# A two-block network on one core: the work around the first attention in another order

## What was changed

The matrix work is the same. It changes the following:

- In the start of a sequence the gates are transposed, and their rows copied, before the down projections of expert pairs 2 and 3. The first chunk's scores wait for five key and query copies instead of six; the sixth copy is awaited later, and ScalarE copies projection 6 before `gates_t`. The fifth down projection (`experts_down(4)`) is issued before the state update of chunk 0.
- In the last chunk (c = 7) the turns of pairs 0 and 1 come before the values projection, and `queries_keys(0)` of block 1 comes after it. The two banks of `queries_keys(0)` and `(1)` are swapped.
- `chunk_turn(6)` comes after `queries_keys(2)`.
- The last chunk's output is normalised and given gamma and beta by two VectorE instructions, with GpSimd computing only the inverse root. `finish_chunk` is split: `project_gated` (product of output and gate) and the rest, which chunks 5 and 6 run later.
- In the tail, `finish2(4)` and `finish2(5)` come before the top values, `finish2(6)` between the top values and their indices, and `finish2(7)` after.

```diff
-    qk_banks = (1, 2, 4, 5, 6, 7)
+    qk_banks = (2, 1, 4, 5, 6, 7)
...
# GpSimd
+                    norm_rstd(NC - 1)
                     rstd2(2, NC - 2, NC - 1)
-                    norm_affine(NC - 1)
                     rstd2(3, NC - 1, NC)
...
# ScalarE
-                        act.wait_ge(s["top_ok"], at("top_ok"))
+                        act.wait_ge(s["top_ok"], at("top_ok", -NC))
...
-                    experts_relu(2)
-                    experts_relu(3)
                     for b in range(NG):
                         act.wait_ge(s["gtp_ok"], at("gtp_ok", b + 1))
                         nc.scalar.copy(gate_rows[:, b * 512:(b + 1) * 512], bank[gate_banks[b]][32:64, :]).then_inc(s["gx_ok"], 1)
+                    experts_relu(2)
+                    experts_relu(3)
...
+                    first_queries_keys(6)
                     for b in range(NG):
                         nc.scalar.copy(gates_t[:, 4 * b:4 * b + 4, :], bank[gate_banks[b]][:].rearrange("p (c t) -> p c t", t=P))\
                           .then_inc(s["gt_ok"], 1)
-                    first_queries_keys(6)
                     first_queries_keys(7)
...
# VectorE
                     for c in range(NC):
                         for j in range(3):
                             causal_scores(c, j)
+                        if c + 1 == NC:
+                            normalise_output(c - 1)
...
                         else:
 
+                            finish_chunk(c - 2)
                             dve.wait_ge(s["rs2"], at("rs2", 2))
...
-                        if c:
-                            finish_chunk(c - 1)
                         if c + 1 < NC:
+                            if c:
+                                project_gated(c - 1)
+                            if 0 < c < NC - 2:
+                                finish_chunk(c - 1)
                             middle_state(c + 1)
-                        else:
-                            experts_gate(c)
-                        normalise_output(c)
-                        if c + 1 == NC:
-                            dve.wait_ge(s["rs2"], at("rs2", 3))
-                            normalise2(NC - 2)
-
+                            if c < NC - 2:
+                                normalise_output(c)
+
+                    last_chunk = NC - 1
+                    dve.wait_ge(s["ost_ok"], at("ost_ok", 2 * NC))
+                    nc.vector.scalar_tensor_tensor(o_norm[:], o_tok[:], o_mom[:, 0:1], bc_gamma[:], ALU.subtract, ALU.mult)\
+                      .then_inc(s["onorm_ok"], 1)
+                    project_gated(last_chunk - 1)
+                    dve.wait_ge(s["onorm_ok"], at("onorm_ok", NC))
+                    dve.wait_ge(s["ors_ok"], at("ors_ok", NC))
+                    nc.vector.scalar_tensor_tensor(o_norm[:], o_norm[:], o_rstd[:], bc_beta[:], ALU.mult, ALU.add)\
+                      .then_inc(s["obet_ok"], 1)
+                    gated_output(last_chunk)
+                    finish_chunk(last_chunk - 1)
+                    experts_gate(last_chunk)
...
                     head_gate(dve, 3)
+                    finish2(4)
+                    finish2(5)
                     head_top(dve)
-                    for c in range(4, NC):
-                        finish2(c)
+                    finish2(6)
+                    head_index(dve)
+                    finish2(7)
...
# TensorE
                     first_queries_keys(4)
                     first_queries_keys(5)
-                    experts_down(2)
-                    experts_down(3)
                     pe.wait_ge(s["gates_ok"], at("gates_ok", 7))
                     pe.wait_ge(s["hr_ok"], at("hr_ok", 2))
                     for b in range(NG):
                         for j in range(4):
                             mm = nc.tensor.transpose(bank[gate_banks[b]][:, j * P:(j + 1) * P], gates[:, 4 * b + j, :], ident[:])
                         mm.then_inc(s["gtp_ok"], 1)
+                    experts_down(2)
+                    experts_down(3)
...
                         if c == 0:
-                            pe.wait_ge(s["qk_ok"], at("qk_ok", 6))
+                            pe.wait_ge(s["qk_ok"], at("qk_ok", 5))
...
                         parity_scores(c)
+                        if c + 1 == NC:
+                            pe.wait_ge(s["f1_ok"], at("f1_ok", c))
+                            pair_turn(0)
+                            pe.wait_ge(s["ktok_ok"], at("ktok_ok", c))
+                            pe.wait_ge(s["f2_ok"], at("f2_ok", c - 1))
+                            pair_turn(1)
...
                         else:
-                            pe.wait_ge(s["f1_ok"], at("f1_ok", c))
-                            pair_turn(0)
-                            pe.wait_ge(s["ktok_ok"], at("ktok_ok", c))
-                            pe.wait_ge(s["f2_ok"], at("f2_ok", c - 1))
-                            pair_turn(1)
+                            queries_keys(0)
+                        if c == 0:
+                            pe.wait_ge(s["qk_ok"], at("qk_ok", 6))
...
                         if c:
                             output_turn(c - 1)
+                        else:
+                            experts_down(4)
...
-                        if c < 4:
+                        if 0 < c < 4:
                             experts_down(4 + c)
...
                     pair_turn(2)
-                    queries_keys(0)
-                    pe.wait_ge(s["sg_ok"], at("sg_ok", NC))
-                    chunk_turn(6)
                     queries_keys(1)
                     output_turn(NC - 1)
                     output_project(NC - 1)
                     queries_keys(2)
+                    pe.wait_ge(s["sg_ok"], at("sg_ok", NC))
+                    chunk_turn(6)
```

More of the change, by code:

```diff
@@ L309, in build_program @@
             (6, "qk_ok qkp_ok qk2p_ok"),
[L310 to L314, removed]
+            (7, "end_ok ogam_ok ktok_ok gates_ok ssum_ok kp_ok ds_ok"),
+            (8, "qx_ok hm_ok ove_ok ors_ok obet_ok hr_ok din_ok dout_ok dst_ok tg_ok tf_ok ots_ok "
+             "yt_ok qk2_ok oc_ok o2t_ok tf2_ok gsel smid_ok vt_ok sg_ok f1_ok state_ok o1_ok "
+             "onorm_ok y_ok f2_ok x_ok xn2_ok rden_ok o2_ok s2_ok nxn_ok f3_ok f4_ok y2_ok hp_ok "
+             "cum_ok vg_ok f_ok ot_ok otok_ok ytp_ok s_ok pv_ok xp_ok o2tp_ok s2p_ok ftp_ok"),
             (16, "sq_ok relu_ok sqh_ok ost_ok st2 sql_ok nst_ok h2p_ok pj_ok x_in"),
@@ L469, in head_top, with head_index @@
         nc.vector.tensor_sub(gdiff[:], top[:, :, 1], top[:, :, 0]).then_inc(s["top_ok"], 1)
+    def head_index(dve):
         for c in range(NC):
@@ L748, in parity_queries, with norm_rstd @@
                           .then_inc(s["qx_ok"], 1)
-                    def norm_affine(c):
+                    def norm_rstd(c):
                         pool.wait_ge(s["ost_ok"], at("ost_ok", 2 * c + 2))
@@ L758, in norm_affine @@
                           .then_inc(s["ors_ok"], 1)
+                    def norm_affine(c):
+                        norm_rstd(c)
                         pool.wait_ge(s["onorm_ok"], at("onorm_ok", c + 1))
@@ L917, in _, with queries_keys @@
                           .then_inc(s["gt_ok"], 1)
-                    first_queries_keys(6)
                     first_queries_keys(7)
+                    def queries_keys(n):
+                        g, kind = n // 3, n % 3
+                        act.wait_ge(s["qk2p_ok"], at("qk2p_ok", n + 1))
+                        cols = slice(g * 512, (g + 1) * 512)
+                        if kind < 2:
+                            nc.scalar.activation(q2[:, kind, cols], bank[qk_banks[n]][:], ACT.Identity,
+                                                 bias=b_q2[:, kind:kind + 1]).then_inc(s["qk2_ok"], 1)
+                        else:
+                            for h in range(2):
+                                nc.scalar.activation(kt[:, h, cols], bank[qk_banks[n]][:], ACT.Identity,
+                                                     bias=b_k2m[:, h:h + 1], scale=par_mask[:, h:h + 1])\
+                                  .then_inc(s["qk2_ok"], 1)
                     for c in range(NC):
+                        if c + 1 == NC:
+                            pair_turned(0)
+                            pair_turned(1)
                         act.wait_ge(s["vg_ok"], at("vg_ok", c + 1))
@@ L932, in _ @@
                         else:
-                            pair_turned(0)
-                            pair_turned(1)
+                            queries_keys(0)
                         def experts_gate():
@@ L977, in _ @@
                     pair_turned(2)
-                    queries_keys(0)
-                    chunk_turned(6)
                     queries_keys(1)
@@ L982, in _ @@
                     queries_keys(2)
+                    chunk_turned(6)
                     low_rank(0)
@@ L1167, in gated_output @@
                             dve.wait_ge(s["ytp_ok"], at("ytp_ok", c))
```

(47 more changed lines are left out.)

## The computation

```python
# block 0: gated linear attention, 16 heads of 16, and 8 experts of width 64, top two
q, k, v = xn @ Wq, xn @ Wk, xn @ Wv
gk = log_sigmoid(xn @ Wgk1 @ Wgk2 + bgk2) / 16
state = state * exp(gk)[..., None] + v[..., None] * k[..., None, :]   # one step a token
out = einsum('bhvk,bhk->bhv', state, q)
out = (out - mean) / sqrt(var + 1e-5) * gamma + beta
s = (out * silu(xn @ Wg)) @ Wout
top_k_logits, top_k_idx = top_k(xn @ w_gate, 3)          # the first two are used
gates = scatter(softmax(top two))
f = sum_e gates[e] * 0.5 * (relu(xn @ Wd[e] + bd[e]) @ Wu[e] + bu[e])
x = x + s * silu(f);  xn = layernorm(x)
# block 1: attention in a window of 64 tokens (16 query heads, 2 key heads),
#          and a ternary ffn of width 1024 with squared relu and a low-rank part
```

## The kernel as it stood

| | value |
|---|---|
| time, median of 3 | 3718.62 us (3715.4 to 3726.18) |
| time of the profiled execution | 3713.08 us |
| span of the profiled execution | 3711.4 us |
| granted TensorE clock, mean | 0.994 |
| TensorE (PE) busy | 3420.2 us, 92% |
| VectorE (DVE) busy | 2515.5 us, 68% |
| ScalarE (ACT) busy | 1928.1 us, 52% |
| GpSimd (POOL) busy | 1279.9 us, 34% |

### One profiled run, no edit

One profiled execution on the slowest core, in us unless ns is written; L12 is line 12 of the kernel. 1 busy time (PEld: TensorE's weight loads), 2 busy tenths in 40 slices (PEclk: granted clock), 3 DMA queues, 4 the chain that ended last, 5 costly groups with the idle time before them and its releaser, 6 DMA issues. The chain is left out here.

```text
span 3711.4 us, 89270 instructions
## 1 busy us (share of the span) xinstructions
PE 3420.2 (92%) x34684; PEld 2299.6 (62%) x34684; DVE 2515.5 (68%) x6040; ACT 1928.1 (52%) x4295; POOL 1279.9 (34%) x1489
## 2 busy tenths in 40 slices
PE   3999999999999999999989999999999999999998
PEld 2666666666666666666656666666666666666666
DVE  4666776667677666677656776677666767676667
ACT  2365462645636465463644636546364563646546
POOL 3523324232342423325223251332424234242332
PEclk9999999999999999999999999999999999999999
DMA  3101010010100101001010010101001010010100
GB/s 86 24 14 46 2 39 20 14 46 2 47 13 18 42 14 35 13 24 35 14 36 13 24 35 14 47 2 38 21 15 45 2 47 13 18 42 14 35 13 24
DMA packets 91022, 97.16 MB, mean 26 GB/s; under 512 B 19824, under 2 KB 73696, under 8 KB 90592
## 3 DMA queue, kind: packets, MB, share of 16 engines
q1 hardware_dynamic: 90592, 91.35, 9.1%
HBM read 74.01 MB, written 17.30 MB: 25 GB/s over the span
## 5 line engine op out<-in xcount | busy, mean ns | idle before, releaser
L827 POOL TENSOR_TENSOR qx<-qx 128x512 f32<-128x512 f32 x256 | 278.1, 1091 | 680.3 <-ACT qx L1074 679.4
L1322 DVE TENSOR_REDUCE row_max<-bank 128x4 f32<-128x384 f32 x512 | 271.9, 549 | 134.7 <-PE bank L1694 134.2
L1202 DVE TENSOR_TENSOR am<-bank,causal 128x512 f32<-128x512 f32 x512 | 327.2, 680 | 43.2 <-PE bank L1543 43.2
L1397 DVE TENSOR_TENSOR sq_lo<-qx,sq_hi 128x512 fp32r<-128x512 f32 x256 | 208.0, 813 | 198.4 <-ACT sq_hi L1053 197.9
L925 ACT ACTIVATE tanh_g<-bank 128x256 f32<-128x256 f32 x128 | 49.1, 383 | 468.4 <-PE bank L1432 468.4
L1432 PE MATMUL bank<-w_vg,xt 128*128 128x512 f32 x512 | 253.9, 618 | 0.0
L821 POOL TENSOR_TENSOR xl<-xt,xh 128x1024 fp32r<-128x1024 f32 x32 | 75.3, 2354 | 469.2 <-DVE xh L1368 469.2
L1473 PE MATMUL bank<-xt,w_down 128*128 128x512 f32 x512 | 235.5, 592 | 0.0
L1810 PE MATMUL bank<-sq_hi,pj_t 128*128 128x512 f32 x512 | 214.7, 419 | 16.4 <-DVE sq_lo L1397 9.9
L1329 DVE TENSOR_TENSOR am<-bank,row_max 128x384 f32<-128x384 f32 x384 | 214.0, 557 | 13.1
L744 POOL TENSOR_TENSOR qx<-qt,par_mask 128x512 f32<-128x512 f32 x128 | 139.2, 1088 | 194.9 <-ACT qt L447 155.4
(11 more groups left out here) (258 smaller groups left out, 8709.1 us busy)
## 6 DMA issues: line engine op xcount, KB each, us to landing
g_wide<-gate_rows SPq DMA_DIRECT2D x64, 512.0 KB, 6.5
qt<-in_L_attn_x SPq DMA_DIRECT2D x136, 128.0 KB, 2.3
x<-in_L_attn_x SPq DMA_DIRECT2D x128, 128.0 KB, 2.2
out<-x SPq DMA_DIRECT2D x128, 128.0 KB, 1.7
x<-in_L_ffn_w_fc SPq DMA_DIRECT2D x1, 1024.0 KB, 5.6
attn<-in_L_ffn_w_proj SPq DMA_DIRECT2D x1, 1024.0 KB, 7.9
w_up<-in_L_ffn_Wu SPq DMA_DIRECT2D x1, 512.0 KB, 5.8
w_down<-in_L_ffn_Wd SPq DMA_DIRECT2D x2, 256.0 KB, 3.5
```

The source lines that it names most:

```text
L827: nc.gpsimd.tensor_tensor(sq[:, n % 3, :], relu[:, n % 3, :], relu[:, n % 3, :], ALU.mult)\
L1202: nc.vector.tensor_tensor(am_tiles[:, :, j], bank[3 + j][:].rearrange("p (f e t) -> p f e t", f=2, e=2), causal[:].unsqueeze(1).unsqueeze( ...
L1322: nc.vector.tensor_reduce(row_max[:, j, :], scored, AX.X, ALU.max, negate=(j == 0))\
L1397: nc.vector.tensor_tensor(sq_lo[:, n % 3, :], sq[:, n % 3, :], sq_hi[:, n % 3, :].bitcast(F32), ALU.subtract)\
```

## Expected

TensorE, busy 92% of the span, was taken as the bound, so removed waits count: start and tail 3.5 us plus end 2.8 make 6.3 a sequence, about 100 for 16, plus a little for the clock: 3615 us, range 3585 to 3645.

## On the chip

The changed kernel takes 3584.32 us (median of 4, 3583.81 to 3585.05); the kernel before, measured with it, takes 3719.7 us (median of 4, 3715.4 to 3726.18). The two profiled executions are 3711.4 and 3582.8 us long, 128.6 us apart.

A forecast was written before the change was run, and what follows sets the result against it.

The forecast's parts named there:

- The new wait of 0.9 us ahead of the cumulative sum: Start of a sequence: with the gates' turning moved away, the relu of expert pair 3 shows as a 0.9 us wait.
- The start and tail: Start of a sequence and the tail's two waits, new relu wait included: 3.5 us gained a sequence.
- Waiting for one key copy fewer: Start of a sequence: waiting for one key copy fewer gives 1.1 us.
- the earlier fifth down projection: Start of a sequence: the earlier down projection gives 0.65 us, of which 0.35 is taken back for a late state.
- The end: End of the first attention, last chunk: 2.8 us gained a sequence after deductions for a bank wait and y's copy.
- Filling the wait on the last chunk's masked scores with a query projection: Last chunk: the 1.9 us projection fills most of the 2.3 us wait; VectorE's earlier masked scores give about 0.4 more.
- The 1.3 us wait on chunk 6: End of the first attention: turning chunk 6 later removes this 1.3 us wait.
- The second query projection: End of the first attention: it shares a bank with chunk 6's output and will wait about 0.5 us.
- the exposed copy of y: End of the first attention: the copy of y stays exposed once, counted against the gain.
- a little: Extra gain, unsized, where the clock is slow after a loop turn, added to about 100 us for 16 sequences.
- The affine part on VectorE: Last chunk: the output's affine part leaves GpSimd, so y is ready about 3 us sooner.
- The way to slower: Last chunk: VectorE's queue delays chunks 6 and 7 by over 7 us, second attention late: 3735 us; slower 0.04.

The follow-up runs named there:

- the last experiments: Two kernels: the kernel before with the gates' turn alone, 3689.85 us; the kernel before with the start's and tail's edits but none of the end's, 3656.82 us.

## Afterwards

### Why the prediction was right in direction and too small

The forecast was 3615 us, 6.3 us a sequence less; measured were 3584.32 us, and 7.4 us less in a typical sequence (224.75 to 217.32 us).

**What bounds the kernel** was taken to be TensorE, stopped only at the seams of the first attention (the start of a sequence, its first chunk, its last chunk and the tail), and the gain to be those stops. That was right and is the main cause of the outcome: TensorE's listed waits at the seams fell by 117.6 us (136.3 us before; 3.3 and 1.5 us are left of them and 13.9 us are new), out of 128.6 us between the two profiled executions. The other 11 us are about what seven falls of the clock cost in the kernel before. The seams add: with the end alone put back to its old order the kernel took 3656.82 us against 3584.32, and a typical start and tail kept their new lengths to 0.01 us.

**The largest single reordering** is to turn the gates ahead of two down projections. From the turn of the gates to the expert matmuls there is a chain through DRAM and GpSimd 11.7 us long; with this part alone undone the kernel took 3650.97 us, 66.6 us more, half of the whole gain of 135.4 us. In the kernel before, the same part done alone gave only 30.1 us (3689.85 us). The difference has two sources: with the other waits ahead of it gone TensorE comes to the chain's end sooner, so the wait would be 3.3 us where it was 2.0; and behind a stop of that length the clock fell to 1.2 GHz in 15 of 16 sequences. So the costs of undoing one part do not add up: this part, the whole end (72.5) and the tail (17.7) make 157 us. The forecast of the whole change is not touched by that, as it counted each listed wait once.

**The new wait of 0.9 us ahead of the cumulative sum** was forecast from a relu that had been hidden behind the turning; it came at 0.87 us in each sequence.

**The start and tail: 3.5 us a sequence forecast,** of which 0.35 were taken back because the state would be late. Measured in a typical sequence: 1.22 in the tail, 0.30 in the start, 2.69 in the first chunk, less 0.27 in chunk 1, 3.9 together. The tail's order alone, undone, cost 17.7 us. The late state did show, as the 0.27 us by which chunk 1 is longer (read from the trace, not from a run of its own); another 0.2 us is left of the wait on the relu of the fifth down projection, of which 0.65 had been counted as gained. Waiting for one key copy fewer (1.1) and the earlier fifth down projection were not undone by themselves. The turn of the gates came 3.44 us sooner, not 3.6, and the hidden rows were still in time by 1.1 us.

**The end: 2.8 us forecast, and this is the step that failed.** A typical end became 3.56 us shorter (22.61 to 19.05 us). Filling the wait on the last chunk's masked scores with a query projection was sized rightly, with VectorE's earlier scores: the 2.3 us are gone, and with the filling alone undone the kernel took 23.4 us more. The 1.3 us wait on chunk 6 is gone from the trace too, as forecast; its part was not undone by itself. But two amounts were taken off that should not have been. The second query projection was to wait 0.5 us for its bank: it starts at 2155.75 us, VectorE having read the bank by 2155.61. And the exposed copy of y was deducted although it stood in the kernel before with the same 13.1 us. Together that is 0.8 us x 16 = 12 us.

**The clock was counted as "a little", and only behind a loop turn; this term was too small too.** Before, it fell to 1.2 GHz in 5 of 16 ends of the profiled execution, 1.5 us each, and in 2 of 16 first chunks, 1.8 and 2.0 us; in the changed kernel it does so in no end and no first chunk. With the end alone in its old order it fell in 10 of 16 ends. The mean granted clock of the profiled executions is 0.994 before and 0.997 after. Seven other executions of the kernel before, measured beside the last experiments, stand at 0.990 to 0.992 and took 3716.65 to 3726.27 us; the profiled one, at 0.994, took 3713.08. That fits the medians lying 135.4 us apart and the two traces 128.6, and the times of the kernel before spreading over 11 us and those of the changed kernel over 1.2 us; this link is read from the runs' mean clocks, not counted sequence by sequence. The Trainium skill, page "TensorE: Matmul & The Clock Gate", section "What's actually happening", says that a gate sets the array's clock to 1.2 or 2.4 GHz by how busy the engine has been recently; the traces agree in the two levels (0.50 or 1.00 in every microsecond in which the clock does not change).

**The sum of the misses.** The gain is 34.6 us more than 16 x 6.3. A typical sequence gained 1.1 us more than forecast, 18 us in all (12 from the two amounts of the end, the rest from start and tail); about 10 us are the other differences between the two traces, the falls of the clock above all; the remaining 7 us lie between the traces and the medians, and that these are clock too was argued, not shown.

**The affine part on VectorE** was forecast to bring y about 3 us sooner. In typical sequences y is ready 16.4 us behind the scores of the last chunk before and 12.4 us behind them after, 4.0 us sooner. With the affine part back on GpSimd y is 1.3 us later, of which 0.55 reach the end, and the kernel took 3593.54 us, 9.2 us more: it is one of the small parts. The rest of y's lead came from the order. The Trainium skill, page "GPSIMD Engine Reference", section "4.1 Engine selection", puts GpSimd at about half of VectorE's speed for elementwise work with two inputs; here such an instruction took 0.73 us on GpSimd and one of the same size 0.43 us on VectorE, 1.7 times as long, and two combined ones of 0.48 us on VectorE did the whole of the normalisation with gamma and beta.

**The way to slower,** VectorE's longer queue delaying chunks 6 and 7, did not show: in that stretch VectorE still has time to wait for GpSimd's inverse roots, 0.51 and 0.68 us.

### What to carry to other kernels

What one reordering at a seam is worth depends on what its neighbours wait for. It follows from the length of the chain that it starts sooner and from the moment at which the bound engine comes to the chain's end: when the waits ahead of it go, the same part can be worth twice as much, as here 67 us against 30. When you estimate a seam, list only waits that the new order adds, and not those that stand in both orders. Look at the granted clock behind each wait of the bound engine in all repetitions, not in one: a stop that costs 2.3 us on paper cost 1.5 us more in a third of the sequences.

### What the runs showed of the hardware

The clock fell behind stops of 2.3 us in some repetitions of the same code and not in others (5, 8 and 10 of 16 ends in three kernels with the same end), behind stops of 1.9 to 2.3 us in 2 of 16 first chunks of the kernel before, behind stops of 3.1 to 3.5 us in 15 of 16, and behind stops of 1.5 us in none of 16. Each fall cost 1.4 to 2.0 us. The times of the kernel before lie 10.8 us apart and those of the changed kernel, without such stops, 1.2 us; but with ten falls in the ends of its profiled execution one kernel's four times lay only 2.2 us apart, so how much such stops make the time vary is not settled by these runs.
